# Row maxima transposed ahead of V's projection, into a bank of the score ring

**Profiler page.** How to read it: one execution, slowest core, us unless ns; L and a number is a source line. 1 busy time by engine, 2 the same in 40 slices (tenths; PEclk the granted TensorE clock), 3 DMA queues, 4 the chain that set the end, 5 groups by cost and what they waited for, 6 DMA issues and landing times.

```text
span 1463.6 us, 34292 instructions
## 1 busy us (share of the span) xinstructions
PE 1384.1 (95%) x13316; PEld 1179.3 (81%) x13316; DVE 1106.3 (76%) x2574; ACT 931.8 (64%) x1857; POOL 1024.1 (70%) x561
## 2 busy tenths in 40 slices
PE   3679999999999999999999999999999999999886
PEld 2457788888888888888888888888888888887775
DVE  3577777878887787788777878887787888877641
ACT  1235766666677666667766666777666667766652
POOL 5167777777876777788677777877777778777750
PEclk7679999999999999999999999999999999999998
DMA  7964445665544566645446665544566655445000
GB/s 99 154 63 56 61 57 72 80 80 63 61 67 65 66 80 80 72 55 70 64 63 78 80 80 55 68 67 66 66 80 80 78 52 70 65 56 63 21 20 15
DMA packets 106752, 98.32 MB, mean 67 GB/s; under 512 B 10496, under 2 KB 85216, under 8 KB 106336
## 3 DMA queue, kind: packets, MB, share of 16 engines
q1 hardware_dynamic: 106592, 96.15, 52.0%
HBM read 28.72 MB, written 8.40 MB: 25 GB/s over the span
## 4 chain that ended last, share of the span: by engine, by line
PE 86%; DMA 5%; DVE 4%; SPq 1%; POOL 1%; issue 1%; ACT 1%; DVEq 0%; ACTq 0%; POOLq 0%
PE bank L599 15%; PE bank L611 13%; PE o_bank L558 9%; PE bank L438 7%; PE bank L525 4%; DMA stack<-mTl 4%; PE bank L460 4%; PE bank L654 4%; PE bank L664 4%; PE bank L532 4%; PE bank L488 4%; PE bank L580 3%; PE bank L566 3%; PE bank L500 3%; PE bank L464 2%; PE bank L528 2%
## 5 line engine op out<-in xcount | busy, mean ns | idle before, releaser
L1201 POOL TENSOR_TENSOR pf<-pf 128x2560 f16<-128x2560 f32 x128 | 570.5, 4457 | 6.1 <-ACT pf L802 0.6
L802 ACT ACTIVATE pf<-bank 128x512 f32<-128x512 f32 (+1 forms) x640 | 349.8, 593 | 89.5 <-PE bank L532 43.1
L1006 DVE TENSOR_REDUCE mx<-bank 128x2 f32<-128x512 f32 (+3 forms) x576 | 363.2, 650 | 19.6 <-PE bank L500 15.9
L1195 POOL TENSOR_SCALAR_AFFINE_SELECT pf<-pf 128x1024 f32<-128x1024 f32 x128 | 140.0, 1094 | 296.7 <-ACT pf L802 296.7
L599 PE MATMUL bank<-nT,wfc 128*128 128x256 f32 x1024 | 248.3, 385 | 1.1 <-DVE o_sb L1087 1.1
L611 PE MATMUL bank<-wm,hid 128*128 128x256 f32 x1024 | 245.4, 383 | 0.0
L987 DVE TENSOR_TENSOR bank<-bank,causal 128x256 f32<-128x256 f32 (+1 forms) x384 | 193.0, 518 | 65.5 <-PE bank L488 63.4
L611 PEld LDWEIGHTS bank<-wm,hid 128*128 128x128 f32 x1024 | 187.1, 190 | 25.9
L599 PEld LDWEIGHTS bank<-nT,wfc 128*128 128x128 f32 x1024 | 184.3, 190 | 21.5 <-issue 1.4
L836 ACT ACTIVATE hid<-bank,bfc 128x256 f32<-128x256 f32 x256 | 105.9, 467 | 102.1 <-PE bank L599 101.7
L558 PE MATMUL o_bank<-vp,pf 128*128 128x49 bf16 (+1 forms) x5120 | 164.0, 185 | 1.8 <-POOL pf L1201 1.8
(11 more groups left out here) (98 smaller groups left out, 2270.1 us busy)
## 6 DMA issues: line engine op xcount, KB each, us to landing
stack<-qk_p SPq DMA_DIRECT2D x128, 166.5 KB, 7.3
stack<-qk_p SPq DMA_DIRECT2D x64, 294.5 KB, 5.1
stack<-qk_p SPq DMA_DIRECT2D x128, 128.0 KB, 6.1
xcs<-in_xc_chan SPq DMA_DIRECT2D x32, 333.0 KB, 2.9
xt<-in_x_tok SPq DMA_DIRECT2D x32, 256.0 KB, 3.8
out<-o_sb SPq DMA_DIRECT2D x32, 256.0 KB, 4.0
ct<-in_ctx_tok SPq DMA_DIRECT2D x32, 77.0 KB
cTt<-in_ctx_chan SPq DMA_DIRECT2D x32, 77.0 KB
```

Source lines behind the costliest of these rows:

```text
L802: nc.scalar.activation(dst, src, ACT.Exp, scale=HD ** -0.5).then_inc(t_done, 1)
L1006: v.tensor_reduce(dst, src, AX_X, ALU.max, negate=True).then_inc(s_done, 1)
L1201: g.tensor_tensor(low(pf[q][:, :]), pf[q][:, :], high(pf[q][:, :]), ALU.subtract).then_inc(pl_ready, 1)
```

**Starting point.**

| | before |
|---|---|
| median of 3 runs | 1466.98 us |
| profiled execution, its own time | 1465.31 us |
| its span in the trace | 1463.6 us |
| TensorE matmul busy | 1384.1 us (95%) |
| TensorE weight load busy | 1179.3 us (81%) |
| VectorE / ScalarE / GpSimd busy | 76% / 64% / 70% |
| granted TensorE clock, mean | 0.973 |

**Computes.**

```python
qkv = x @ w_attn + b_attn                                  # 16 heads of 16
w   = softmax(causal(q k^T / 4)); a_self  = (w v) @ w_oproj + b_oproj
cw  = softmax(q ck^T / 4 + mask);  a_cross = (cw cv) @ w_oproj + b_oproj
n = ln(x + 0.5 * (a_self + a_cross))
h = ln(n + gelu(n @ w_fc + b_fc) @ w_mproj + b_mproj)
# second layer: one head, Q = h, K = V = context
X = h + softmax(h ctx^T / 16) ctx
out = relu(X @ W1.T + b1) @ W2.T + b2 + X
```

**Patch.** The transposed maxima go to bank 2 of the score ring instead of `o_bank`. On TensorE the last score block comes before the fourth up block, and the transposes come before V's projection. On VectorE the last row maximum comes before the normalisation of the last quad. ScalarE and VectorE read the maxima from the new bank.

```diff
--- before.py
+++ after.py
@@ -65,12 +65,12 @@
     1: (("num", 1, 2), ("num", 4, 2), ("row", 0, 1), ("num", 8, 2), ("num", 10, 2), ("row", 4, 1), ("num", 14, 2),
         ("row", 6, 1), ("num", 17, 2), ("num", 19, 2), ("row", 11, 1), ("row", 14, 1), ("row", 17, 1)),
     2: (("num", 2, 2), ("num", 5, 2), ("row", 1, 1), ("row", 2, 1), ("num", 11, 2), ("num", 12, 2), ("row", 5, 1),
-        ("num", 16, 2), ("num", 18, 2), ("row", 9, 1), ("row", 12, 1), ("row", 15, 1)),
+        ("num", 16, 2), ("num", 18, 2), ("row", 9, 1), ("row", 12, 1), ("row", 15, 1), ("max", 0, 1)),
     3: (("project", 0, 0), ("value", 1, 1), ("h_t", 0, 4), ("scores2", 0, 4), ("up", 2, 3), ("up", 3, 3)),
     4: (("va", 0, 5), ("att_t", 0, 3), ("project", 2, 0), ("n_t", 0, 3), ("up", 1, 3), ("p2_t", 0, 4),
         ("value", 0, 0)),
     5: (("project", 1, 0), ("out_proj", 0, 3), ("relu_in", 0, 5), ("relu_out", 0, 5), ("up", 0, 3), ("down", 0, 3)),
-    "o": (("pv", 0, 2), ("pv", 1, 2), ("pv", 2, 2), ("pv", 3, 2), ("max", 0, 1)),
+    "o": (("pv", 0, 2), ("pv", 1, 2), ("pv", 2, 2), ("pv", 3, 2)),
 }
 BANK_OF = {(use, idx): b for b, turns in TURNS.items() for use, idx, _ in turns if b != "o"}
 DEPTH = 6
@@ -415,7 +415,7 @@
 
             def take(s, use, idx=0):
 
-                turns = TURNS["o" if use in ("pv", "max") else BANK_OF[use, idx]]
+                turns = TURNS["o" if use == "pv" else BANK_OF[use, idx]]
                 at_ = [t[:2] for t in turns].index((use, idx))
                 i = s.n + s.age
                 assert turns[at_][2] == s.age
@@ -506,7 +506,7 @@
                 pe.wait_ge(s_done, S_BANKS * (s.n + 1))
                 take(s, "max")
                 for t in range(TB):
-                    mm = nc.tensor.transpose(ob[0:MX, 0, t * P:(t + 1) * P], mx[:, t, :], ident[:, :])
+                    mm = nc.tensor.transpose(at("max", 0)[0:MX, t * P:(t + 1) * P], mx[:, t, :], ident[:, :])
                 mm.then_inc(mt_ready, 1)
 
             def numerators(s, q, n):
@@ -736,10 +736,10 @@
                 do(1, row_scores, 15)
                 do(2, products, 3, 1)
                 do(1, row_scores, 16)
+                do(1, row_scores, 17)
                 do(3, up, 3)
-                do(1, row_scores, 17)
+                do(1, max_transposes)
                 do(0, values, 0)
-                do(1, max_transposes)
 
             run(pe, body, {})
 
@@ -782,7 +782,7 @@
                 act.wait_ge(mt_ready, s.n + 1)
                 if not isinstance(s.n, int) or s.n >= 1:
                     act.wait_ge(max_in[1 - s.par], 32 * (s.half + s.par))
-                nc.scalar.activation(mTh[:, :], ob[0:2 * H, 0, 0:S], ACT.Copy).then_inc(mt_hi, 1)
+                nc.scalar.activation(mTh[:, :], at("max", 0)[0:2 * H, 0:S], ACT.Copy).then_inc(mt_hi, 1)
 
             def exps(s, q, n):
                 if n == 0:
@@ -1009,7 +1009,7 @@
                 dve.wait_ge(mt_hi, s.n + 1)
                 if not isinstance(s.n, int) or s.n >= 1:
                     dve.wait_ge(max_in[1 - s.par], 32 * (s.half + s.par))
-                v.tensor_tensor(mTl[:, :], ob[0:2 * H, 0, 0:S], mTh[:, :], ALU.subtract).then_inc(mt_low, 1)
+                v.tensor_tensor(mTl[:, :], at("max", 0)[0:2 * H, 0:S], mTh[:, :], ALU.subtract).then_inc(mt_low, 1)
 
             def norm(s, q):
                 qn = QUADS * s.n + q
@@ -1095,8 +1095,8 @@
 
                 do(2, row_max, 15)
                 do(2, row_max, 16)
+                do(2, row_max, 17)
                 do(3, norm, 3)
-                do(2, row_max, 17)
                 do(2, max_low)
                 do(3, add_parts, 3)
                 do(1, value_rest, 0)
```

**Predicted.** TensorE was taken to set the pace, losing time only where first numerators wait for the maxima. Gains of 9 us outside the first 300 us and 4 inside, 13 of 1466.98, gave 1454 us, range 1447 to 1463.

**Effect.** Slower: a run takes 3.0% more time than it did.

The changed kernel takes 1511.04 us (median of 4 runs, 1508.14 to 1515.32) against 1466.73 us: the ratio is 1.0302, 95% interval 1.0273 to 1.0331. The forecast was 1454 us, faster. The profiled execution of the changed kernel took 1509.14 us, with a span of 1507.4 us.

What follows compares the result with a forecast made beforehand.

Steps and rivals of the forecast that it cites:

- What bounds the kernel: TensorE sets the pace, nearly always busy; its remaining loss is the first numerators' wait for the low half of the maxima.
- The steps on the engines: In a steady sequence, last row maximum ready before the transposes, ScalarE copying right after gelu, near 738.7, 1.0 us earlier.
- The subtraction and both DMAs follow it: After ScalarE's copy, subtraction and both transfers also move forward; that sequence's 0.43 us wait for the maxima should vanish.
- The gain itself: Less waiting by each sequence's first numerators: 9 us outside the first 300 us plus 4 us inside, together 13 us.
- The 4 us: Gain taken from the 11.6 us wait in four sequences of the first 300 us; head start there one V projection.
- The 9 us: Gain taken outside the first 300 us, from a loss put between 3.9 and 17.8 us.
- the upper bound of 17.8 us: Most that the wait for the maxima could cost outside the first 300 us, taken as 29.4 - 11.6.
- The way to slower that was named: VectorE late with the last maximum, TensorE standing some 0.5 us per sequence before the transposes: about 1475 us; slower 0.06.

**Why the prediction was wrong.**

The prediction argued that the row maxima, if transposed ahead of V's projection, would be copied 1.0 us earlier, that both transfers into the operand stack would follow and land as much earlier, and that the first numerators of a sequence would wait less for them: 9 us less in the steady passes and 4 us less in the first 300 us, 13 us in all. The kernel became 44 us slower, 1511.04 against 1466.73 us.

**The main cause.** The change issues the maxima's two small transfers 1.31 us earlier within a pass, and two bulk transfers, which are next in the same queue, come 1.3 us earlier with them. These carry the lowest bf16 parts of the next sequence's queries and keys (below, the lowest parts; the high parts go out ahead of the maxima). They now run into the maxima while they are under way, and the maxima are had 1.10 us later than before the change (20.01 us after the pass's first stack transfer, 18.91 before). TensorE stands for it in each pass, a pass takes 43.56 us instead of 42.20, and 32 times 1.36 us is 43.5 us. Holding only the lowest parts back, until VectorE has V's first remainder, with the whole change in place, brought the kernel from 1511.04 to 1460.19 us. Undoing only the order of transposes and projection on TensorE brought it to 1465.19 us.

**What bounds the kernel: right.** TensorE with the wait for the maxima was where the time was to be decided. That wait went from 15.5 to 47.6 us on the matmul side, and no other wait of that side moved by over 3 us.

**The steps on the engines: right.** The last row maximum was ready before the transposes (713.10 against 713.61 in one pass), ScalarE copied right behind gelu, and the transfers were issued 1.31 us earlier; 1.0 was forecast.

**"The subtraction and both DMAs follow it": this step failed.** It took the time from issue to landing as a constant, 2.6 us in the pass that it read, and moved it forward. In the changed kernel the mean of 20 middle passes is 5.13 us, against 2.72 before, and one of them showed 5.8 us. The 2.6 us were measured in a lull of the DMA engines (busy shares of 0.10, 0.06 and 0.16 in the three slices of 1 us), between the end of the high parts and the start of the lowest parts. The lull does not move with the maxima: the high parts are released by TensorE's last numerators of the sequence, and the last of them lands at 17.53 us after the pass's first stack transfer before the change and at 18.00 us after it. The lowest parts did move along, since they wait only for their place behind the maxima in the queue.

**The gain itself was mis-sized too.** Even with nothing behind them (the lowest parts held until the maxima had landed) the maxima were had at 18.66 us, 0.25 us earlier than before the change for a head start of 1.31 us, since they were issued while the DMA engines were still full. The forecast had passed the whole head start on to the landing, and counted 9 us for the steady passes and 4 for the first ones. With the lowest parts held in both kernels, the kernel with the change took 1460.19 us and the one without 1461.68 us, so of the 13 us hardly 2 were there to be had by it, and these two are not told apart by their intervals. The 4 us were about right as a wait: with the hold in both, the change lowered the matmul side's wait for the maxima in the first 300 us from 8.7 to 4.8 us. The 9 us were not: in the rest it rose from 1.6 to 4.4 us. There were only 3.9 us of it on the matmul side there before the change, and the upper bound of 17.8 us took the matmul side's 11.6 us off the weight-load side's 29.4 us, whose own share of the first 300 us is 14.2. The hold alone, without the change, won 6.2 us and lowered the wait from 15.5 to 10.3 us over the whole span; how much of these 6.2 us is owed to the collision is not shown, as TensorE's idle time was the same in the two profiled executions (79.5 and 79.8 us).

The Trainium skill, page "DMA: Bandwidth & Descriptors", section "Why a DMA increments its semaphore by 16 and not by 1", says that a transfer is split over the largest number of DMA engines up to 16 that divides the slowest dimension of both sides. For the maxima these are 2 and 32, which makes 2 engines. The trace agrees: each of the maxima's transfers updates its semaphore twice as it lands, and each of the bulk transfers 16 times. Where they travel almost alone, the mean busy share of the 16 engines is 0.06 to 0.17 in slices of 1 us, and 2 of 16 would be 0.125. The section "Two DMAs through the same engine are not ordered" of that page says that within one queue of one DMA engine descriptors start in order; by that rule an earlier issue gains nothing while these two engines have high parts to drain, and the 0.25 us gained for 1.31 us agrees.

**The way to slower that was named did not happen.** It had VectorE late with the last maximum and TensorE standing in front of the transposes. That wait is 1.9 us over the whole span in the changed kernel.

**A smaller term that was not foreseen is the clock.** TensorE's busy time grew by 7.5 us with the same instructions. The granted clock fell for a while after some of the long stalls: it was at 1.2 GHz for 100.8 us in all, 80.5 before, and between 300 and 1200 us twice, after stalls of 2.05 and 1.84 us, where the kernel before had it at 2.4 GHz throughout. Two slices of the changed kernel, behind the wait that ended at 721.69:

```profile
722.00:723.00 1.00, 1.00 (x6) 0.85 (x5) 0.00 (x0) 0.83 (x1) 0.00 (x0) 0.76 0.80 254
723.00:724.00 1.00, 1.00 (x4) 0.76 (x3) 0.00 (x0) 0.99 (x3) 0.00 (x0) 0.50 0.77 282
```

0.50 is 1.2 GHz of 2.4. The next matmuls of the second MLP product paid for it: 3.25 us for 8 of them, and 1.89 us for 8 of them ahead of the stall.

```profile
716.90 1.89 PE L611 MATMUL bank<-wm,hid 128*128 128x256 f32 x8
...
722.15 3.25 PE L611 MATMUL bank<-wm,hid 128*128 128x256 f32 x8
```

This is a consequence of the collision, not a second cause: with the lowest parts held in the changed kernel, TensorE was busy for 1377.3 us instead of 1391.6 and at 1.2 GHz for 70.1 us.

**What stays open.** The runs show that the two streams must not overlap, but not where they meet: in the queues of the two DMA engines, at the memory of the stack, of which they write different partitions in two buffers, or in the making of the descriptors. The packets say only that they took longer: of those of 512 bytes, the size of the maxima's packets and of some of the lowest parts', the ones that started in the last 1.2 us before the maxima landed took 99 ns in the changed kernel (median over 20 middle passes) and 53 ns where the lowest parts were held until that landing. Spreading the maxima over more DMA engines was not tried.

**What to carry to other kernels.**

A time from issue to landing belongs to the traffic around it. Before a transfer is moved forward, look in slices of 1 us at what the DMA engines do at the new moment, and at what stands behind it in the same queue and will move along with it. A small transfer on the critical path wants its bulk neighbours held back until it is through, but only just, if they too are waited for: here the hold until VectorE had V's first remainder was worth 51 us, and a hold that let them go 1.7 us later, when the maxima had landed, gave back 37 of them.

**What was not expected of the hardware.**

- Two transfers of 16.0 KB, issued back to back, were waited for 2.6 us after the second one's issue in a lull, and 5.8 us when two bulk transfers were issued 0.74 us behind them, although these come later in the same queue.
- An earlier issue by 1.31 us into a full set of DMA engines (busy shares of 1.13 and 0.60 in slices of 1 us in one pass) brought the data 0.25 us earlier, with nothing issued behind them until they had landed.
- One stall of TensorE of 2.05 us was followed by a granted clock of 0.76 and 0.50 in the next slices of 1 us, although TensorE was busy all through both, and the next 8 matmuls of one product took 3.25 us instead of 1.89.
